# Gate arithmetic of a Mamba block with experts: moved between the two half scans of a step on VectorE

## Chip, cores and metric

One Trainium2 chip, one core of it. The metric is the time of one execution on the device in microseconds (us), the median over several runs. Lower is better.

## What is computed

Four sequences (batches) of 512 tokens with 128 features pass through a selective scan (Mamba) branch and then through a gated mixture of 8 experts. Cut to what matters here:

```python
h = _layernorm(x, axis=-1) * (1 + ca) + sa
# attention branch, per batch
x_conv = silu(causal_conv(x_main)); delta = softplus(delta_raw * dt_w + dt_b)
dA = exp(delta[..., None] * A)                       # (B, L, 256, 16)
dBx = (delta * x_conv)[..., None] * B_in[:, :, None, :]
h_t = dA_t * h_{t-1} + dBx_t                         # scan over the 512 tokens
y_t = einsum('bdn,bn->bd', h_t, C_t)                 # sum over the 16 states
y = (y + D * x_conv) * silu(z); x = x + ga * (y @ W_out)
# expert branch, per token
residuals = norm(x - x Vg_e Vg_e^T)                  # 8 experts
rw = softmax(-residuals); mask = (rw > 1/8) & top2(rw)
fw = rw * mask; w = fw / sum(fw)
out = x @ Wp^T + bp + sum_e w_e * (x @ We_e^T + be_e); x = x + gb * out
```

## The kernel before

The work is cut into 64 steps, step s being batch s // 16 and state s % 16. One step takes tiles of 128 x 512 in two halves (h = 0, 1: the 256 inner channels). ScalarE makes dA with an exponential (line 676), TensorE spreads the row of B over the partitions into one PSUM bank Bps (`spread_B`, lines 1277 and 1283), VectorE multiplies it with dx into PSUM tile Dps (`dbx_half`, line 938), VectorE scans each half (line 981), GpSimd multiplies both halves with C (line 559, tile prod), and TensorE sums the products over the states into Yps (`nsum`, lines 1265 and 1267). There is one Bps bank: TensorE may spread B for step s+2 once VectorE has made both halves of Dps for step s+1.

Each engine works through its instructions in order. The order of the pieces is one list, written by `plan()`: HEAD, then the 64 steps, each a piece "scan" and behind it all other pieces whose number in the tables FRONT, BACK, SUM, SPREAD and SETUP lies below s + 1, then TAIL. Every engine walks the list and issues its own part of each piece. For VectorE, "scan" of step s is: scan of half 0, scan of half 1, and then both halves of the product with B for step s+1.

The gate of batch q (0, 1, 2) stands among the steps of the next batch; that of batch 3 is in TAIL. Its VectorE pieces are

- "vec_ranka": two comparisons over pairs of experts, tiles lt and eq (lines 1157, 1158), 128x256 elements, inputs in SBUF
- "vec_gate1": the smallest residual rmin (line 1139). ScalarE waits for it for the exponentials ge ("act_gexp", line 895), and stands in order before its copy base ("act_base", line 918)
- "vec_rankb": rank (line 1166). It waits for GpSimd, which corrects lt by the ties in two instructions ("count_ties", lines 507 and 513), and these wait for eq
- "vec_gate2": a chain of eight small instructions gs, msk, keep, fw, sw, swz, rsw, w (lines 1171 to 1190). ScalarE waits for w before it weights the expert products (tile ew, line 909), and with that frees the PSUM banks G in which TensorE makes them (pieces "pe_c.." , lines 1469 and 1470).

"vec_y0" and "vec_y1" (tile y, line 1103) close a batch: they wait until TensorE has summed all 16 products of the batch.

The numbers put vec_ranka and vec_gate1 of batch 0 behind step 28 and the other two behind step 29; all four of batch 1 behind step 48, with vec_y0 and vec_y1 of batch 2 between the first two and the last two; vec_gate1 and vec_ranka of batch 2 behind step 60 and the other two behind step 61.

Of the kernel before, what the change touches and what calls it, by code (L numbers as in the profile page):

```python
# [16 lines left out]
ALU = mybir.AluOpType  # L17
# [10 lines left out]
NH = DI // P  # L28
# [121 lines left out]
]  # L150
SILUS = ("act_x0", "act_x1", "act_z0", "act_z1")
EXPS = ("first", "scan", "last", "act_rstd1", "act_rstd2", "act_exp0", "act_soft0", "act_soft1", "act_sqrt", "act_gexp")


def plan():

    placed = [(at, name, 0) for name, at in SETUP.items()]
    for q in range(NB - 1):
        placed += [(NS * (q + 1) + at, name, q) for name, at in BACK[q].items()]
    for q in range(1, NB):  # L160
        for i, (name, at) in enumerate(FRONT[q - 1].items()):
            at = NS * (q - 1) + at
            placed.append((at if at > 0 else 0.0001 * i, name, q))
    for s in range(NB * NS):
        if s < NB * NS - BEHIND:
            placed.append((s + SUM[s], "nsum", s))
        if s >= B_AHEAD:
            placed.append((s - B_AHEAD + SPREAD[s - B_AHEAD], "spread", s))
    placed.sort(key=lambda entry: entry[0])
    order, i = list(HEAD), 0  # L170
    for s in range(NB * NS):
        order.append(("scan", s))
        while i < len(placed) and placed[i][0] < s + 1:
            order.append(placed[i][1:])
            i += 1
    order += [("last", 0)] + [("nsum", s) for s in range(NB * NS - BEHIND, NB * NS)] + [entry[1:] for entry in placed[i:]]
    for name in TAIL:
        order.append(("pe_busy", name) if isinstance(name, int) else (name, NB - 1))


    pieces = ["vec_top"]
    for j in range(NT):
        for i in range(2):
            pieces += [f"pe_c{j}{i}", f"act_c{j}{i}"]
        pieces += [f"sum{j}"]
    unmasked = [(name, q) for q in range(NB, 2 * NB) for name in pieces + ["sum_s", "sum_g", "sum_x", "sp_out"]]
    return order, unmasked
# [23 lines left out]

def adaln_mamba_experts(nc, x, W_in, taps, smalls, W_x, W_out, We_Wp, be_bp, VgT, cT, wmod, eye, rows_dram, out):
    order, unmasked = plan()
    with ExitStack() as ctx:
        def sb(name, shape, dt=F32):
            return ctx.enter_context(nc.sbuf_tensor(name, shape, dt))

        def ps(name, shape):
            return ctx.enter_context(nc.psum_tensor(name, shape, F32))


        ND, NHB, NPB, NBK, NC = 4, 4, 4, 1, 5
# [154 lines left out]
        dA = sb("dA", [P, ND, NH, T])  # L377
        hs = sb("hs", [P, NHB, NH, T])
# [37 lines left out]
        Dps = ps("Dps", [P, NH, T])  # L416
# [239 lines left out]
        def _(act):  # L656
# [263 lines left out]
            for i, (name, q) in enumerate(order):  # L920
                piece(name, q)
                if name in SILUS and next(n for n, _ in order[i + 1:] if n in SILUS or n in EXPS) in EXPS:
                    act.preload_act_table_set("natural_log_exp_and_others")  # L923
# [6 lines left out]
        def _(vec):  # L930
            def dbx_half(s, h):

                q = s // NS
                vec.wait_ge(Bps_done, s + 1)
                vec.wait_ge(dx_ready, NH * q + h + 1)
                if s > 0:
                    vec.wait_ge(scan_done, NH * (s - 1) + h + 1)
                vec.tensor_tensor(Dps[:, h], dx[:, q % 2, h], Bps[:, s % NBK], ALU.mult).then_inc(dBx_ready, 1)  # L938
# [19 lines left out]
            def piece(name, q):  # L958
# [13 lines left out]
                elif name == "scan":  # L972
                    s = q
                    if s >= NHB:
                        vec.wait_ge(prod_ready, s - NHB + 1)
                    for h in range(NH):
                        if s == 0 and h == 1:
                            dbx_half(0, 1)
                        vec.wait_ge(dA_half if h == 0 else dA_ready, s + 1)
                        vec.wait_ge(dBx_ready, NH * s + h + 1)  # L980
                        vec.tensor_tensor_scan(hs[:, s % NHB, h], dA[:, s % ND, h], Dps[:, h], 0.0, ALU.mult, ALU.add  # L981
                                               ).then_inc(scan_done, 1)
                    if s < last_s:
                        dbx(s + 1)
                    if s >= SHARED_FROM:
# [30 lines left out]
                elif name in ("vec_taps0", "vec_taps1"):  # L1016
                    h = int(name[-1])
# [35 lines left out]
                elif name in ("vec_pre0", "vec_pre1"):  # L1053

                    h = int(name[-1])
# [8 lines left out]
                elif name in ("vec_w0", "vec_w1"):  # L1064

                    h = int(name[-1])
# [3 lines left out]
                elif name[:-1] == "soft_correct" and q == 0:  # L1070

                    h = int(name[-1])
# [7 lines left out]
                elif name[:-1] == "soft_add" and q == 0:  # L1080

                    h = int(name[-1])
# [13 lines left out]
                elif name in ("vec_y0", "vec_y1"):  # L1096

                    h = int(name[-1])
# [30 lines left out]
                elif name[:3] == "sq_" and q == NB - 1:  # L1129
                    j, i = int(name[-1]), "ab".index(name[4])  # L1130
# [88 lines left out]
                elif name in ("vec_half0", "vec_half1"):  # L1219

                    i = int(name[-1])
# [14 lines left out]
            for name, q in order:  # L1236
                piece(name, q)
            vec.wait_ge(flag_ready, 1)
            with vec.If(vec.value_load(flag[:, :]) == 0):
                for name, q in unmasked:  # L1240
                    piece(name, q)
# [294 lines left out]
```

## Time and profile before

| what | us |
|---|---|
| median of 3 runs | 318.6 |
| lowest and highest run | 317.61, 320.3 |
| the profiled execution | 318.71 |
| span of its profile (first to last instruction) | 316.9 |

The profile is that of one execution; its span and about 1.8 us around it make its time. PE is TensorE, PEld its weight loads, DVE VectorE, ACT ScalarE, POOL GpSimd. A row of a timeline has the start in us from the beginning of the span, the duration, the engine, the line of the kernel, the operation, tiles out<-in, and the count of instructions where like ones are merged (the duration is then from the start of the first to the end of the last). A bracket tells how long the engine was idle before, and what ended that. A float32 product with 512 columns counts as two MATMULs in the trace, so one nsum with its two halves is x4. On VectorE each instruction's end overlaps the start of the next by about 0.1 us, so spacings are taken from start to start.

### The profile page before, as it was taken

The numbers are of one execution on the slowest core, as the hardware profiler recorded it, in microseconds if no ns is written. First come the engines' busy times: TensorE is split into PE (matmuls) and PEld (weight loads), VectorE is DVE, ScalarE is ACT, GpSimd is POOL, SyncE is SP. The second block draws the span as 40 slices with busy tenths as digits, with TensorE's granted clock in tenths as the row PEclk, the third lists the DMA queues.
The fourth block names the chain that finished last, engine by engine and source line by source line (L and its number), as shares of the span: only waits on it lengthen the run. The fifth ranks groups of instructions, "written<-read, shape, count | busy, mean of one in ns | idle before, by whom it ended". The sixth has DMA issues, their size and how long they took to land.

```text
span 316.9 us, 4155 instructions
## 1 busy us (share of the span) xinstructions
PE 292.5 (92%) x864; PEld 136.6 (43%) x864; DVE 285.8 (90%) x456; ACT 237.9 (75%) x616; POOL 246.5 (78%) x176
## 2 busy tenths in 40 slices
PE   4997999999998999999998989999899999996994
PEld 4552444344434443344453424344434345443454
DVE  3569999999999999999999998999999999946792
ACT  2277769999989998878798999974966975542641
POOL 4005998999999999975999999995699997399000
PEclk9997699999999999999999989999999999999999
DMA  7605121033124222310110421232022131000101
GB/s 212 159 4 167 34 68 66 16 101 84 39 81 113 65 74 73 100 67 33 66 69 5 153 80 34 68 114 85 34 64 72 52 94 53 2 2 0 33 0 39
DMA packets 15001, 21.19 MB, mean 67 GB/s; under 512 B 1655, under 2 KB 6267, under 8 KB 14974
## 3 DMA queue, kind: packets, MB, share of 16 engines
q1 hardware_dynamic: 14678, 20.76, 22.0%
q8 instruction: 9, 0.15, 0.2%
q10 hardware_dynamic: 296, 0.13, 0.2%
q14 instruction: 18, 0.15, 0.2%
HBM read 19.71 MB, written 1.18 MB: 66 GB/s over the span
## 4 chain that ended last, share of the span: by engine, by line
issue 39%; PE 25%; DVE 22%; ACT 8%; POOL 3%; DMA 1%; ACTq 0%; DVEq 0%; POOLq 0%
DVE hs L981 8%; DVE Dps L938 6%; PE Yps L1267 4%; PE G L1359 3%; ACT dA L676 3%; POOL prod L559 2%; PE G L1435 2%; PE Bps L1277 2%; PE G L1470 1%; PE G L1345 1%; PE G L1479 1%; PE Yps L1265 1%; PE G L1367 1%; DVE xn L1014 1%; DMA taps<-in_taps 1%
## 5 line engine op out<-in xcount | busy, mean ns | idle before, releaser
L559 POOL TENSOR_TENSOR prod<-hs,C_sb 128x1024 f32<-128x1024 f32 (+1 forms) x64 | 147.7, 2320 | 19.3 <-DVE hs L981 19.0
L981 DVE TENSOR_TENSOR_SCAN hs<-dA,Dps 128x512 f32<-128x512 f32 x128 | 148.6, 1200 | 0.2
L1267 PE MATMUL Yps<-prod,ident 128*128 128x512 f32 x256 | 121.0, 602 | 1.8 <-POOL prod L559 1.4
L676 ACT ACTIVATE dA<-delta,A 128x511 f32<-128x511 f32 x128 | 83.4, 724 | 3.3 <-DVE delta L1085 2.7
L938 DVE TENSOR_TENSOR Dps<-dx,Bps 128x512 f32<-128x512 f32 x128 | 81.3, 679 | 2.6 <-PE Bps L1283 1.5
L1267 PEld LDWEIGHTS Yps<-prod,ident 128*128 128x128 f32 x256 | 48.5, 193 | 56.9 <-issue 49.1
L909 ACT ACTIVATE ew<-G,w 128x128 f32<-128x128 f32 x104 | 28.3, 432 | 16.4 <-PE G L1470 8.9
L1435 PE MATMUL G<-M,h2T 128*128 128x512 f32 x64 | 30.4, 592 | 0.0
L1283 PE MATMUL Bps<-bc,selB 96*128 96x512 bf16 x58 | 22.5, 387 | 4.8 <-DVE Dps L938 4.7
L1470 PE MATMUL G<-W,h2T 128*128 128x512 f32 x52 | 26.6, 591 | 0.0
L1359 PE MATMUL G<-hT,Wc 128*128 128x512 f32 (+3 forms) x56 | 25.9, 606 | 0.0
L493 POOL TENSOR_TENSOR dlog<-dlog,dw 128x512 f32<-128x512 f32 x7 | 9.3, 1327 | 16.6 <-DVE dlog L493 16.6
L1283 PEld LDWEIGHTS Bps<-bc,selB 96*128 96x128 bf16 x58 | 5.7, 98 | 28.3 <-DVE Dps L938 20.7
L1435 PEld LDWEIGHTS G<-M,h2T 128*128 128x128 f32 x64 | 12.1, 190 | 12.1 <-issue 10.7
L863 ACT ACTIVATE G<-G 128x128 f32<-128x128 f32 x48 | 12.5, 260 | 6.2 <-PE G L1435 6.2
L1359 PEld LDWEIGHTS G<-hT,Wc 128*128 128x128 f32 x56 | 10.9, 198 | 13.6 <-issue 13.5
L619 POOL TENSOR_TENSOR ew<-ew 128x512 f32<-128x512 f32 x12 | 15.7, 1306 | 0.0
L872 ACT ACTIVATE G<-G 128x128 f32<-128x128 f32 x48 | 12.4, 259 | 2.6 <-PE G L1435 2.6
L684 ACT ACTIVATE xn<-x_sb,shift,rstd 128x128 f32<-128x128 f32 x24 | 9.8, 480 | 3.3 <-POOL shift L591 3.3
L1470 PEld LDWEIGHTS G<-W,h2T 128*128 128x128 f32 x52 | 9.9, 191 | 5.5 <-issue 4.3
L923 ACT ACT_TABLE_LOAD x9 | 11.5, 1283 | 0.2
L1469 PE MATMUL G<-b9s,one 96*128 96x512 bf16 x26 | 9.9, 380 | 1.0 <-ACT ew L909 1.0
(202 smaller groups left out, 402.4 us busy)
## 6 DMA issues: line engine op xcount, KB each, us to landing
C_sb<-rows_dram SPq DMA_DIRECT2D x64, 256.0 KB, 3.1
x_sb<-in_x SPq DMA_DIRECT2D x4, 256.0 KB, 6.1
out<-x_sb SPq DMA_DIRECT2D x3, 256.0 KB, 2.4
W<-in_W SPq DMA_DIRECT2D x1, 576.0 KB, 7.4
Win<-in_W_in SPq DMA_DIRECT2D x1, 256.0 KB, 4.2
wm<-in_wmod SPq DMA_DIRECT2D x1, 256.0 KB, 4.5
ew<-in_VgT SPq DMA_DIRECT2D x1, 256.0 KB, 6.9
out<-x_sb SPq DMA_DIRECT2D x2, 128.0 KB, 2.5
```

The source lines that it names most:

```text
L559: pool.tensor_tensor(prod[:, s % NPB, 0:halves], hs[:, s % NHB, 0:halves], C_sb[:, s % NC].unsqueeze(1).to_broadcast([P, halves, T]), ALU. ...
L619: pool.tensor_tensor(ew[:, j, 0:4], ew[:, j, 0:4], ew[:, j, 4:8], ALU.add).then_inc(quad_ready, 1)
L676: act.activation(dA[:, s % ND, h, 1:T], delta[:, q % 2, h, 1:T], ACT.Exp, scale=A[:, h, n:n + 1]).then_inc(dA_half if h == 0 else dA_ready, 1)
L863: act.activation(g[:, e * P:(e + 1) * P], g[:, e * P:(e + 1) * P], ACT.Square, accum_out=r2[:, q, j, e:e + 1]).then_inc(sqa_some if e < NE ...
L909: act.activation(ew[:, j, 4 * i + e], c[:, e * P:(e + 1) * P], ACT.Identity, scale=w[:, j, 4 * i + e:4 * i + e + 1]).then_inc(ew_some if e ...
L938: vec.tensor_tensor(Dps[:, h], dx[:, q % 2, h], Bps[:, s % NBK], ALU.mult).then_inc(dBx_ready, 1)
L981: vec.tensor_tensor_scan(hs[:, s % NHB, h], dA[:, s % ND, h], Dps[:, h], 0.0, ALU.mult, ALU.add).then_inc(scan_done, 1)
L1267: mm = pe.matmul(Yps[:, h], ident[:, :], prod[:, s % NPB, h], start=False, stop=(n == NS - 1))
L1283: pe.matmul(Bps[:, s % NBK], selB[0:NR, n:n + 1].to_broadcast([NR, P]), bc[:, q % 2], start=True, stop=True).then_inc(Bps_done, 1)
L1359: mm = pe.matmul(g[:, i:], Wc[:, KC - 1 - i, h * P:(h + 1) * P], hT[:, q % 2, 0:T - i], start=(i == 0), stop=(i == KC - 1))
L1435: pe.matmul(g[:, :], h2T[:, q, j * P:(j + 1) * P], M[:, 4 * i:4 * i + 4].rearrange("p e i -> p (e i)"), start=True, stop=True).then_inc(ra ...
L1470: pe.matmul(c, h2T[:, q % NB, j * P:(j + 1) * P], W9[:, i * T:(i + 1) * T], start=False, stop=True).then_inc(c_done, 1)
```

## The change

The four pieces of the gate on VectorE are held back when the list is written, and go behind the first half of the next step's scan. For this "scan" is cut in two: "scan" is now only the scan of half 0 on VectorE, and a new piece "scan_rest" is the scan of half 1 and the products with B for the next step. No other engine has a part in "scan_rest"; all that it does for "scan" stays at "scan". TAIL is unchanged.

```diff
+BETWEEN = ("vec_ranka", "vec_gate1", "vec_rankb", "vec_gate2")
@@ plan()
-    order, i = list(HEAD), 0
+    order, i, between = list(HEAD), 0, []
     for s in range(NB * NS):
         order.append(("scan", s))
+        order += between
+        order.append(("scan_rest", s))
+        between = []
         while i < len(placed) and placed[i][0] < s + 1:
-            order.append(placed[i][1:])
+            (between if placed[i][1] in BETWEEN else order).append(placed[i][1:])
             i += 1
+    order += between
@@ vector engine
-                    for h in range(NH):
-                        if s == 0 and h == 1:
-                            dbx_half(0, 1)
-                        vec.wait_ge(dA_half if h == 0 else dA_ready, s + 1)
-                        vec.wait_ge(dBx_ready, NH * s + h + 1)
-                        vec.tensor_tensor_scan(hs[:, s % NHB, h], dA[:, s % ND, h], Dps[:, h], 0.0, ALU.mult, ALU.add
-                                               ).then_inc(scan_done, 1)
+                    vec.wait_ge(dA_half, s + 1)
+                    vec.wait_ge(dBx_ready, NH * s + 1)
+                    vec.tensor_tensor_scan(hs[:, s % NHB, 0], dA[:, s % ND, 0], Dps[:, 0], 0.0, ALU.mult, ALU.add
+                                           ).then_inc(scan_done, 1)
+                elif name == "scan_rest":
+                    s = q
+                    if s == 0:
+                        dbx_half(0, 1)
+                    vec.wait_ge(dA_ready, s + 1)
+                    vec.wait_ge(dBx_ready, NH * s + 2)
+                    vec.tensor_tensor_scan(hs[:, s % NHB, 1], dA[:, s % ND, 1], Dps[:, 1], 0.0, ALU.mult, ALU.add
+                                           ).then_inc(scan_done, 1)
                     if s < last_s:
                         dbx(s + 1)
```

VectorE's order at the gate of batch 1, before, from the products with B of step 49 on (the scans of step 48 stand ahead of them; hs is the scan, Dps the product with B):

```order
L938 TENSOR_TENSOR Dps<-dx,Bps 128x512 x2
L1157 TENSOR_TENSOR lt<-r 128x256
L1158 TENSOR_TENSOR eq<-r 128x256
L1139 TENSOR_REDUCE rmin<-res 128x4
L1103 TENSOR_TENSOR y<-zz,Yps 128x512 x2
L1166 TENSOR_REDUCE rank<-lt 128x32
L1171 TENSOR_REDUCE gs<-ge 128x4
L1173 SCALAR_TENSOR_TENSOR msk<-ge,gs 128x32
```

The same place on VectorE now (its lines are some 10 higher):

```order
L943 TENSOR_TENSOR Dps<-dx,Bps 128x512 x2
L1113 TENSOR_TENSOR y<-zz,Yps 128x512 x2
L983 SCALAR_TENSOR_TENSOR hs<-dA,Dps 128x512
L1167 TENSOR_TENSOR lt<-r 128x256
L1168 TENSOR_TENSOR eq<-r 128x256
L1149 TENSOR_REDUCE rmin<-res 128x4
L1176 TENSOR_REDUCE rank<-lt 128x32
L1181 TENSOR_REDUCE gs<-ge 128x4
L1183 SCALAR_TENSOR_TENSOR msk<-ge,gs 128x32
```

The gate has gone behind y as well as behind the half scan of step 49, and only rmin is left between eq and rank. VectorE's order at the gate of batch 2, before, from the products with B of step 61 on:

```order
L938 TENSOR_TENSOR Dps<-dx,Bps 128x512 x2
L1139 TENSOR_REDUCE rmin<-res 128x4
L1157 TENSOR_TENSOR lt<-r 128x256
L1158 TENSOR_TENSOR eq<-r 128x256
L981 SCALAR_TENSOR_TENSOR hs<-dA,Dps 128x512 x2
L938 TENSOR_TENSOR Dps<-dx,Bps 128x512 x2
L1166 TENSOR_REDUCE rank<-lt 128x32
L1171 TENSOR_REDUCE gs<-ge 128x4
```

The same place on VectorE now:

```order
L943 TENSOR_TENSOR Dps<-dx,Bps 128x512 x2
L983 SCALAR_TENSOR_TENSOR hs<-dA,Dps 128x512
L1149 TENSOR_REDUCE rmin<-res 128x4
L1167 TENSOR_TENSOR lt<-r 128x256
L1168 TENSOR_TENSOR eq<-r 128x256
L991 SCALAR_TENSOR_TENSOR hs<-dA,Dps 128x512
L943 TENSOR_TENSOR Dps<-dx,Bps 128x512 x2
L983 SCALAR_TENSOR_TENSOR hs<-dA,Dps 128x512
L1176 TENSOR_REDUCE rank<-lt 128x32
L1181 TENSOR_REDUCE gs<-ge 128x4
```

Both parts of the gate have moved back by one half scan. Batch 0 is cut in the same way at steps 29 and 30. The order on TensorE, ScalarE, GpSimd and SyncE is the same before and now.

## Rows read from the trace of the kernel before

**Rows 1.** Page, part 1: busy time and share of the span.
```profile
PE 292.5 (92%) x864; PEld 136.6 (43%) x864; DVE 285.8 (90%) x456; ACT 237.9 (75%) x616; POOL 246.5 (78%) x176
```
**Rows 2.** Waits, VectorE, 60 to 280 us (total us, times, longest).
```profile
DVE rest L1049 <- ACT bc L812: 0.4, 1, 0.4
```
**Rows 3.** One line's instructions: VectorE's lt and msk, durations in ns.
```profile
L1157 DVE TENSOR_TENSOR lt<-r x4: 427/1047/1612, 138.7 to 300.5; 128x256 f32<-128x256 f32 x4
...
L1173 DVE SCALAR_TENSOR_TENSOR msk<-ge,gs x4: 191/520/849, 143.6 to 303.1; 128x32 f32<-128x32 f32 x4
```
**Rows 4.** Timeline, gate of batch 2, VectorE and GpSimd.
```profile
261.10 4.82 POOL L559 TENSOR_TENSOR prod<-hs,C_sb 128x1024 f32<-128x1024 f32 x2
...
264.67 1.53 DVE L1157 TENSOR_TENSOR lt<-r 128x256 f32<-128x256 f32 x1
...
266.12 0.41 DVE L1158 TENSOR_TENSOR eq<-r 128x256 f32<-128x256 f32 x1
...
266.46 2.32 DVE L981 TENSOR_TENSOR_SCAN hs<-dA,Dps 128x512 f32<-128x512 f32 x2
...
267.43 0.72 POOL L513 TENSOR_TENSOR lt<-lt,eq 128x256 f32<-128x256 f32 x1
268.70 1.26 DVE L938 TENSOR_TENSOR Dps<-dx,Bps 128x512 f32<-128x512 f32 x2
268.86 2.35 POOL L559 TENSOR_TENSOR prod<-hs,C_sb 128x1024 f32<-128x1024 f32 x1 [0.71 <-DVE hs L981]
...
270.41 0.85 DVE L1173 SCALAR_TENSOR_TENSOR msk<-ge,gs 128x32 f32<-128x32 f32 x1
```
**Rows 5.** Timeline, TensorE behind the gate of batch 2 and at the last step.
```profile
271.27 1.98 PE L1267 MATMUL Yps<-prod,ident 128*128 128x512 f32 x4 [0.29 <-POOL prod L559]
...
279.71 1.95 PE L1267 MATMUL Yps<-prod,ident 128*128 128x512 f32 x4 [0.43 <-DVE prod L990]
```
**Rows 6.** Timeline, gate of batch 0, VectorE and GpSimd.
```profile
138.69 0.56 DVE L1157 TENSOR_TENSOR lt<-r 128x256 f32<-128x256 f32 x1
...
142.00 2.35 POOL L559 TENSOR_TENSOR prod<-hs,C_sb 128x1024 f32<-128x1024 f32 x1 [0.37 <-DVE hs L981]
...
143.55 0.85 DVE L1173 SCALAR_TENSOR_TENSOR msk<-ge,gs 128x32 f32<-128x32 f32 x1
```
**Rows 7.** Timeline of 145 to 192 us: TensorE, and VectorE's one wait.
```profile
154.74 1.98 PE L1267 MATMUL Yps<-prod,ident 128*128 128x512 f32 x4 [0.71 <-POOL prod L559]
...
185.89 1.39 PE L1336 MATMUL G<-ident,xn 128*128 128x128 f32 x4 [1.27 <-ACT xn L684]
187.11 3.40 PE L1267 MATMUL Yps<-prod,ident 128*128 128x512 f32 x4
...
190.95 1.30 DVE L938 TENSOR_TENSOR Dps<-dx,Bps 128x512 f32<-128x512 f32 x2 [1.52 <-PE Bps L1283]
```
**Rows 8.** Timeline, gate of batch 1, VectorE and TensorE.
```profile
213.74 3.60 PE L1267 MATMUL Yps<-prod,ident 128*128 128x512 f32 x8
...
216.30 1.61 DVE L1157 TENSOR_TENSOR lt<-r 128x256 f32<-128x256 f32 x1
...
217.84 0.41 DVE L1158 TENSOR_TENSOR eq<-r 128x256 f32<-128x256 f32 x1
...
218.27 1.27 DVE L1103 TENSOR_TENSOR y<-zz,Yps 128x512 f32<-128x512 f32 x2
...
219.90 0.42 DVE L1166 TENSOR_REDUCE rank<-lt 128x32 f32<-128x256 f32 x1 [0.36 <-POOL lt L513]
...
221.81 2.33 DVE L981 TENSOR_TENSOR_SCAN hs<-dA,Dps 128x512 f32<-128x512 f32 x2
...
223.17 0.39 PE L1469 MATMUL G<-b9s,one 96*128 96x512 bf16 x1 [1.04 <-ACT ew L909]
...
226.42 0.38 PE L1283 MATMUL Bps<-bc,selB 96*128 96x512 bf16 x1
227.47 1.27 DVE L938 TENSOR_TENSOR Dps<-dx,Bps 128x512 f32<-128x512 f32 x2
```

## Prediction

> **What bounds the kernel now.** I read the page first: TensorE is busy 92% and VectorE 90% of the span [rows 1], so neither share says who is late. Then the instructions by line, then the timeline of each gate on all engines. The reader is to see two things. First, VectorE hardly ever waits between 60 and 280 us: one wait of 1.52 us for a row of B [rows 7], one of 0.36 us for the ties [rows 8] and one of 0.4 us for ScalarE [rows 2] are all that the view of its waits lists. Second, the same instruction has very different lengths. Two comparisons of the same shape stand side by side at batch 2, lt with 1.53 us and eq with 0.41 us [rows 4], and lt takes from 0.43 to 1.61 us, msk from 0.19 to 0.85 us over the four batches [rows 3]. VectorE loses time inside instructions, not between them.
>
> What the long ones have in common is GpSimd. At batch 2 two products of GpSimd run until 261.10 + 4.82 = 265.92 us; lt starts at 264.67 and eq can only start at 266.12. msk starts at 270.41 while a product runs until 268.86 + 2.35 = 271.21 us, and ends at 271.26 [rows 4]. At batch 0 msk ends at 144.40, the product at 144.35 [rows 6]. rank reads one SBUF tensor and takes 0.42 us [rows 8]; lt and msk read two. The Trainium skill, "SBUF — State Buffer", section "Who interferes with whom", has the rule: a VectorE instruction with two SBUF inputs and a GpSimd instruction that reads SBUF exclude each other, whoever started first keeps the port to its end. By it the length goes with the place and the move can remove it. If the lengths belonged to the instructions, the move would carry them along; that is rival C below.
>
> **The change part by part.** Nothing is added or removed: the same instructions, waits and DMAs, in another order on VectorE alone. GpSimd's product of step s starts when scan half 1 is done and takes 2.35 us. Behind the scan come Dps (268.70 - 266.46 = 2.24 us for a pair of scans, so 1.12 a half; Dps pair to the next instruction 1.18). The gate met the last 2.35 - 1.18, some 1.2 us of the product; behind one more half scan (1.12) it meets nearly none of it, where GpSimd started on time.
>
> *Batch 2.* lt had 1.53 - 0.43 = 1.10 us of blocking, msk 0.85 - 0.19 = 0.66 [rows 3, 4]. lt would now start at 264.67 + 1.12 = 265.79, and the product ends at 265.92, so eq stays at about 266.13: all 1.10 is saved. The ties on GpSimd end where they did (267.43 + 0.72 = 268.15), the product follows at once instead of 268.86 and ends at 270.5; msk at 270.42 meets 0.1 us of it. VectorE saves 1.1 + 0.6 = 1.7 us. That is more than reaches the end, as TensorE is next: behind the gate it waited 0.29 us for the product and, before the sum of the last step, 0.43 us for VectorE's half product [rows 5]. Two sums follow each other by 3.60 - 1.88 = 1.72 us (the x8 row, of two sums, less the 1.88 that one lasts) [rows 8], so each wait really holds 0.16 us more. TensorE comes earlier by 0.29 + 0.43 + 0.32 = 1.04 us, and its other work between is back to back. From there the tail hangs on TensorE. **-1.0 us**; bounds 0 (TensorE keeps its pace) and -1.7.
>
> *Batch 0.* Likewise lt saves 0.56 - 0.43 = 0.13. But the ties wait for eq, which comes some 1.0 us later (a half scan less the 0.13), and GpSimd, which was free for its next product at 142.00 - 0.37 = 141.63 [rows 6], is now free at about 142.6 and ends it at 145.0; msk, which now starts at about 144.5, still loses 0.5 us. In all VectorE gains 0.13 + 0.66 - 0.5, roughly 0.3 to 0.5 us, and w comes 0.7 us later (1.12 less this gain), which delays ScalarE's weighting and the banks behind it. TensorE had 0.71 us of slack before 154.74, where it waited for GpSimd [rows 7]; a delay of 0.7 just fills that. What follows to 190 us on TensorE and ScalarE stays in place, and there VectorE waits 1.52 us for TensorE [rows 7]: it gets there earlier and waits longer. **0**; bounds -0.5 (the chain moves with VectorE) and +0.7 (with w).
>
> *Batch 1.* Here the list has y between the two parts, and the change moves the gate behind it. Three terms. (a) y would start at 216.30, but the sum it needs ends at 213.74 + 3.60 = 217.34 [rows 8]: a new wait of 1.04 us that the blocked lt had covered (216.30 + 1.54 + 0.43 = 218.27). (b) lt saves its 1.61 - 0.43 = 1.18 us. (c) From the start of eq to that of rank are 219.90 - 217.84 = 2.06 us, set by the two tie instructions on GpSimd. In that gap y did 1.19 us of work; now only rmin stands there, so the wait of 0.36 us grows by 1.19 to 1.55. Sum: 1.04 - 1.18 + 1.19 = +1.05 us. Nothing of the gate is hidden by y any more, and what is queued behind the waiting rank is the whole chain up to w, then scan half 1 of step 49, for which GpSimd waits too.
>
> A fourth term hangs on w. The 1.05 us, and the half scan of 1.12 that w now has ahead of it, move w by 2.17 us. TensorE already waited for a bank that ScalarE frees behind w (at 223.17) [rows 8]; it issues three expert products and then the row of B for step 51, at 226.42 + 2.17 = 228.59, done 0.38 later at 228.97. VectorE wants it at 227.47 + 1.05 = 228.52. It waits 0.45 to 0.5 us more. **+1.5 us**; bounds +0.5 (if TensorE's sum for y is there earlier) and +2.7 (if lt is still blocked).
>
> No later slack takes this back: VectorE has no wait from step 51 to the end of batch 2's gate.
>
> Sum: 0 + 1.5 - 1.0 = +0.5 us on the profiled execution of 318.71, thus 319.2; that execution is 0.1 above the median of 318.6, so the forecast is 319.1. A measurement here can tell about 1%, some 3.2 us; this is no change that it could tell.
>
> **The rivals.**
>
> A, TensorE's clock falls at batch 1 (slower). The granted clock fell once in this region: after TensorE had waited 1.27 us and then done transposes fed piecemeal, its sum at 187.11 took 3.40 us instead of 1.88, the lower of the two levels (1.2 for 2.4 GHz), and cost VectorE the wait of 1.52 us [rows 7]. The change makes TensorE wait longer behind the gate of batch 1: one wait of 1.04 us [rows 8] becomes 1.04 + 2.17 = 3.2 us, with one expert product in its midst. It decides if the clock falls there, since the row of B for step 51 stands right behind: three expert products at half speed add some 1.5 to 1.8 us before it. 319.1 + 1.7 = 320.8. Against it: a wait of 1.04 us there did not make it fall. The Trainium skill, "TensorE: Matmul & The Clock Gate", Part 1, says that the moment of a change is not tied to the kernel's start and varies by run; by that this may differ between executions, and no row here shows it.
>
> B, the gains stay and the losses don't (faster). If the fall of the clock at 187 us goes, as VectorE's and TensorE's instructions meet otherwise, the wait of 1.52 us goes and batch 0's 0.4 us is kept: 319.1 - 1.9 = 317.2. If besides y found its sum ready, all blocking 0.8 + 1.2 + 1.7 = 3.7 us would be won: 315.0. Against it: nothing in the order makes TensorE's sum earlier.
>
> C, the lengths move along, because they don't come from GpSimd. Then batch 2 gives 0, batch 0 nothing, batch 1 loses 1.5 + 1.2 = 2.7 us: 318.6 + 2.7 = 321.3. Against it: the ends of products match the ends of blocking within 0.3 us in all three rows that show both [rows 4, 6].
>
> **How the numbers follow.** The forecast (within about 1 us of 319.1) 0.60; A 0.17; B 0.15, of it 0.04 with all of the blocking; C 0.08. The range leaves out the outer parts of B and C: 317.1 to 321.2. Over 1% faster is below 315.4: 0.04. Over 1% slower is above 321.8: A together with a growth of the batch 1 waits, or C with a clock fall, 0.06. The rest, 0.90, is within 1%.
>
> **What would show it.** In the profile of the changed kernel: lt at batches 1 and 2 at 0.43 to 0.6 us; msk at batch 0 still above 0.5 us, at batch 2 below 0.4; a new wait of y for TensorE of about 1.0 us at batch 1; rank's wait for GpSimd there of about 1.5 us; the wait of Dps for TensorE at step 51 of about 0.5 us; the wait at 190 us grown to nearly 2 us; TensorE without a wait before the last sum. The prediction is wrong if batch 1 costs VectorE nothing (y's sum was ready), if lt keeps its 1.6 us, or if TensorE takes over the whole 1.7 us of batch 2.

## The result: slower by 1.6%, and the profile after

The changed kernel takes 324.7 us (median of 6 runs, 323.36 to 325.73) against 320.06 for the kernel before in the same comparison (6 runs, 317.61 to 322.8): a ratio of 1.0157, interval 1.0125 to 1.0189. The forecast was 319.1 us with a range of 317.1 to 321.2. Forecast and range missed it, and so did every rival. Of the 5.6 us between forecast and result, 1.5 are the kernel before itself, whose median was 318.6 us in the 3 runs that the forecast started from; the change was forecast at +0.5 us and measured at +4.6. Medians are over all runs, while ratios leave out runs that took over 1.5% more than the fastest run of the same kernel (in the later comparisons 14 of 73 runs of the kernel before, and none of any other). The profiled execution took 324.24 us, its span 322.3.

Page of the changed kernel, part 1, against [rows 1]:

```profile
PE 295.6 (92%) x864; PEld 137.7 (43%) x864; DVE 284.8 (88%) x456; ACT 238.4 (74%) x616; POOL 246.5 (76%) x176
```

VectorE is busy 1.0 us less, so the blocking did shrink; TensorE is busy 3.1 us more with the same 864 instructions, so its clock was lower somewhere. The lengths of lt and msk, against [rows 3] (min/median/max in ns):

```profile
L1167 DVE TENSOR_TENSOR lt<-r x4: 398/408/427, 139.7 to 306.1; 128x256 f32<-128x256 f32 x4
...
L1183 DVE SCALAR_TENSOR_TENSOR msk<-ge,gs x4: 191/316/1324, 144.4 to 308.7; 128x32 f32<-128x32 f32 x4
```

lt, which took up to 1.61 us, takes 0.40 to 0.43 everywhere. msk has a new longest, 1.32 us. VectorE's waits in 60 to 290 us, of which [rows 2] had one line (that view ended at 280, so y and x_sb of the tail are new here only by the window):

```profile
DVE Dps L943 <- PE Bps L1293: 4.1, 4, 2.0
DVE x_sb L1125 <- PE G L1425: 3.6, 1, 3.6
DVE y L1113 <- PE Yps L1277: 3.2, 2, 2.2
DVE rank L1176 <- POOL lt L518: 1.5, 1, 1.5
DVE rest L1059 <- ACT bc L817: 0.4, 1, 0.4
```

I followed the same instruction in both timelines; the difference of its starts tells where time was lost. The last column is what was added since the row above.

| instruction | before, us | after, us | difference | added |
|---|---|---|---|---|
| scan half 0 of step 48 | 212.88 | 212.38 | -0.50 | -0.50 |
| Dps behind step 49 (batch 1's gate is over) | 224.06 | 224.62 | +0.56 | +1.06 |
| Dps behind step 50 (for step 51) | 227.47 | 230.16 | +2.69 | +2.13 |
| Dps behind step 60 | 263.40 | 266.11 | +2.71 | 0 |
| Dps behind step 62 (batch 2's gate is over) | 274.68 | 276.74 | +2.06 | -0.65 |
| y, first half | 281.70 | 283.86 | +2.16 | +0.10 |
| first transpose of xn in the tail (TensorE) | 289.33 | 292.56 | +3.23 | +1.07 |
| first expert product of the tail (TensorE) | 298.94 | 304.57 | +5.63 | +2.40 |

So there are three places: batch 0's gate -0.5 (0.04 of it was there before the first moved instruction), batch 1's gate and what follows +3.2, batch 2's -0.65; and then a tail that costs 3.5 us.

*Batch 0*, VectorE: msk, and every wait for a row of B up to batch 1's gate, where [rows 7] had the one of 1.52 us.

```profile
144.45 0.44 DVE L1183 SCALAR_TENSOR_TENSOR msk<-ge,gs 128x32 f32<-128x32 f32 x1
...
147.19 1.27 DVE L943 TENSOR_TENSOR Dps<-dx,Bps 128x512 f32<-128x512 f32 x2
...
151.10 1.29 DVE L943 TENSOR_TENSOR Dps<-dx,Bps 128x512 f32<-128x512 f32 x2 [0.41 <-PE Bps L1293]
...
190.06 1.29 DVE L943 TENSOR_TENSOR Dps<-dx,Bps 128x512 f32<-128x512 f32 x2 [1.11 <-PE Bps L1293]
...
194.09 1.29 DVE L943 TENSOR_TENSOR Dps<-dx,Bps 128x512 f32<-128x512 f32 x2 [0.51 <-PE Bps L1293]
```

*Batch 1*, VectorE, to be read beside [rows 8]:

```profile
216.87 1.28 DVE L1113 TENSOR_TENSOR y<-zz,Yps 128x512 f32<-128x512 f32 x2 [0.98 <-PE Yps L1277]
...
219.20 0.40 DVE L1167 TENSOR_TENSOR lt<-r 128x256 f32<-128x256 f32 x1
...
221.58 0.42 DVE L1176 TENSOR_REDUCE rank<-lt 128x32 f32<-128x256 f32 x1 [1.55 <-POOL lt L518]
...
224.62 1.27 DVE L943 TENSOR_TENSOR Dps<-dx,Bps 128x512 f32<-128x512 f32 x2
...
230.16 1.29 DVE L943 TENSOR_TENSOR Dps<-dx,Bps 128x512 f32<-128x512 f32 x2 [2.04 <-PE Bps L1293]
```

and TensorE there:

```profile
221.52 0.39 PE L1479 MATMUL G<-b9s,one 96*128 96x512 bf16 x1 [0.99 <-ACT base L923]
221.75 1.02 PE L1480 MATMUL G<-W,h2T 128*128 128x512 f32 x2
224.85 0.61 PE L1479 MATMUL G<-b9s,one 96*128 96x512 bf16 x1 [2.07 <-ACT ew L914]
225.25 1.91 PE L1480 MATMUL G<-W,h2T 128*128 128x512 f32 x2
...
229.74 0.38 PE L1293 MATMUL Bps<-bc,selB 96*128 96x512 bf16 x1
```

The two waits are the forecast ones. But behind them the same pair of products takes 1.91 instead of 1.02 us. TensorE needs 229.74 - 224.85 = 4.89 us from the bank to the row of B, where it needed 226.42 - 223.17 = 3.25: 1.64 us more, and VectorE waits 2.04 us instead of about 0.4.

*Batch 2*, VectorE and GpSimd, to be read beside [rows 4]:

```profile
268.49 0.42 DVE L1167 TENSOR_TENSOR lt<-r 128x256 f32<-128x256 f32 x1
...
271.48 1.21 DVE L983 TENSOR_TENSOR_SCAN hs<-dA,Dps 128x512 f32<-128x512 f32 x1
...
273.12 1.32 DVE L1183 SCALAR_TENSOR_TENSOR msk<-ge,gs 128x32 f32<-128x32 f32 x1
...
270.82 3.58 POOL L564 TENSOR_TENSOR prod<-hs,C_sb 128x1024 f32<-128x1024 f32 x2
```

The x2 of GpSimd is the whole product of step 61 and, at once behind it, the half product of step 62: for the last two steps GpSimd makes only half 0, and VectorE the other half. That half product needs nothing but scan half 0, which is done just ahead of the gate. It ends at 270.82 + 3.58 = 274.40; msk ends at 273.12 + 1.32 = 274.44.

*The tail*, VectorE, GpSimd and TensorE of the kernel before:

```profile
288.83 3.01 DVE L1014 TENSOR_SCALAR xn<-x_sb,mv,rstd 128x128 f32<-128x128 f32 x4
...
289.00 1.31 POOL L634 TENSOR_TENSOR acc<-acc,base 128x512 f32<-128x512 f32 x1
...
289.33 0.30 PE L1336 MATMUL G<-ident,xn 128*128 128x128 f32 x1 [1.13 <-DVE xn L1014]
...
292.07 7.04 PE L1435 MATMUL G<-M,h2T 128*128 128x512 f32 x16
```

and of the changed one:

```profile
290.99 4.23 DVE L1024 TENSOR_SCALAR xn<-x_sb,mv,rstd 128x128 f32<-128x128 f32 x4
...
291.07 1.26 POOL L639 TENSOR_TENSOR acc<-acc,base 128x512 f32<-128x512 f32 x1
...
292.56 0.49 PE L1346 MATMUL G<-ident,xn 128*128 128x128 f32 x2 [2.21 <-DVE xn L1024]
...
295.54 9.20 PE L1445 MATMUL G<-M,h2T 128*128 128x512 f32 x16
```

Four xn stand against GpSimd's sums of batch 2. Before, the first xn began 0.17 us ahead of the sum with base and got through; now it begins 0.08 us ahead, and TensorE gets its first result only behind the end of that sum, 291.07 + 1.26 = 292.33. TensorE waits 2.21 us instead of 1.13, and the residual products take 9.20 instead of 7.04 us. Windows of TensorE (length, busy, count, granted clock as a share of 2.4 GHz, DMA share, GB/s), first of the changed kernel, then of the one before:

```profile
224.00:228.00 4.00, 3.15 (x5) 0.60 0.00 0
293.00:299.50 6.50, 4.76 (x8) 0.51 0.14 40
```

```profile
288.00:292.00 4.00, 1.18 (x5) 1.00 0.00 0
292.00:299.00 7.00, 7.00 (x18) 1.00 0.13 37
```

Two new stretches lie at or near 0.5, which is the 1.2 GHz level; the kernel before ran this part of its tail at 2.4 GHz.

Where the lead of xn went can be read from what stands ahead of it. Two lengths are the same in both: from the first y to the first xn 7.13 us, and from the end of GpSimd's last product to its sum with base 9.99 us. What differs is y against that product. Before:

```profile
277.75 1.26 POOL L559 TENSOR_TENSOR prod<-hs,C_sb 128x512 f32<-128x512 f32 x1 [2.75 <-DVE hs L981]
...
281.70 1.29 DVE L1103 TENSOR_TENSOR y<-zz,Yps 128x512 f32<-128x512 f32 x2 [2.14 <-PE Yps L1267]
```

and after:

```profile
276.98 0.39 PE L1479 MATMUL G<-b9s,one 96*128 96x512 bf16 x1 [0.69 <-ACT ew L914]
...
279.81 1.27 POOL L564 TENSOR_TENSOR prod<-hs,C_sb 128x512 f32<-128x512 f32 x1 [5.42 <-DVE hs L983]
280.22 3.59 PE L1277 MATMUL Yps<-prod,ident 128*128 128x512 f32 x8
...
283.86 0.69 DVE L1113 TENSOR_TENSOR y<-zz,Yps 128x512 f32<-128x512 f32 x1 [2.22 <-PE Yps L1277]
```

With w late, TensorE waits 0.69 us for ew, and its last two sums, which stood apart before ([rows 5]: the last one waited 0.43 us for VectorE's product), run as one block. y comes 283.86 - 281.08 = 2.78 us behind the product in place of 281.70 - 279.01 = 2.69: these 0.09 us are the lead that xn lost. The experiments below bear it out. In all nine profiles with rank, mask and weights of batch 2 between the half scans (the changed kernel, experiments 1 to 4, 6, 7, 9, 10) y comes 2.77 or 2.78 us behind the product and TensorE waited 0.52 to 0.70 us for ew; in the four with these where they were (the kernel before, experiments 5, 8, 11) it is 2.68 or 2.69 us, without that wait.

### The profile page after: what moved, and what is told of

Read it like the earlier page. It is cut to its first block, busy times and chain, and to the rows that moved or that the text cites. A ratio compares the mean times of both kernels' runs of the same rounds, so it can differ in the third digit from the quotient of the medians.

```text
span 322.3 us, 4155 instructions
## 1 busy us (share of the span) xinstructions
PE 295.6 (92%) x864; PEld 137.7 (43%) x864; DVE 284.8 (88%) x456; ACT 238.4 (74%) x616; POOL 246.5 (76%) x176
## 3 DMA queue, kind: packets, MB, share of 16 engines
HBM read 19.71 MB, written 1.18 MB: 65 GB/s over the span
## 4 chain that ended last, share of the span: by engine, by line
issue 40%; PE 28%; DVE 21%; ACT 7%; POOL 1%; DMA 1%; ACTq 0%; DVEq 0%; POOLq 0%
DVE Dps L943 6%; DVE hs L983 5%; PE G L1480 4%; PE Yps L1277 4%; PE G L1369 3%; PE G L1445 3%; DVE hs L991 3%; ACT dA L681 2%; PE Bps L1287 2%; DVE xn L1024 1%; PE G L1479 1%; PE G L1377 1%; PE G L1355 1%; PE G L1489 1%; PE Yps L1275 1%
## 5 line engine op out<-in xcount | busy, mean ns | idle before, releaser
L983 DVE TENSOR_TENSOR_SCAN hs<-dA,Dps 128x512 f32<-128x512 f32 x64 | 77.5, 1211 | 0.1
L991 DVE TENSOR_TENSOR_SCAN hs<-dA,Dps 128x512 f32<-128x512 f32 x64 | 76.5, 1195 | 0.1
L1445 PE MATMUL G<-M,h2T 128*128 128x512 f32 x64 | 32.6, 629 | 0.0
L1480 PE MATMUL G<-W,h2T 128*128 128x512 f32 x52 | 27.9, 617 | 0.0
L1445 PEld LDWEIGHTS G<-M,h2T 128*128 128x128 f32 x64 | 13.0, 205 | 13.4 <-issue 11.4
```

The lines of the kernel that those rows point to most:

```text
L983: vec.tensor_tensor_scan(hs[:, s % NHB, 0], dA[:, s % ND, 0], Dps[:, 0], 0.0, ALU.mult, ALU.add).then_inc(scan_done, 1)
L991: vec.tensor_tensor_scan(hs[:, s % NHB, 1], dA[:, s % ND, 1], Dps[:, 1], 0.0, ALU.mult, ALU.add).then_inc(scan_done, 1)
L1445: pe.matmul(g[:, :], h2T[:, q, j * P:(j + 1) * P], M[:, 4 * i:4 * i + 4].rearrange("p e i -> p (e i)"), start=True, stop=True).then_inc(ra ...
L1480: pe.matmul(c, h2T[:, q % NB, j * P:(j + 1) * P], W9[:, i * T:(i + 1) * T], start=False, stop=True).then_inc(c_done, 1)
```

## The experiments

All are edits of the changed kernel, except the one that starts from the kernel before. Three comparisons were made, with medians of the kernel before of 319.93, 320.78 and 319.85 us; ratios are to the kernel before in the same comparison, round by round, so they can differ by some tenths of a per cent from the quotient of two medians; differences between two experiments are no better than that. "GpSimd waits" is this edit, which makes GpSimd's first sum of batch 2 wait until all four xn are done; it takes the collision out of the tail and leaves the rest:

```diff
                     pool.wait_ge(pair_ready, NT * (turn(q) + 1))
+                    if q == NB - 2:
+                        pool.wait_ge(xn_some, NT)
                     if turn(q) > 0:
```

**1. Batch 1's gate as before.**

```diff
-(between if placed[i][1] in BETWEEN else order)
+(between if placed[i][1] in BETWEEN and placed[i][2] != 1 else order)
```

> The changed kernel, but the gate of batch 1 stands where it stood before; batches 0 and 2 stay between the half scans. Theory (the loss is made at batch 1, by y ahead of the gate, and by what hangs on it): the wait of y, the wait of 1.5 us for the ties and the wait of 2.0 us for the row of B of step 51 are gone, VectorE reaches the last row of B some 1 us earlier than before the change; 319 us, or 320 to 322 if xn at the end still meets GpSimd's sums and TensorE's clock falls there. Rival (the two other gates or the cut of the scan into two pieces cost the time): still 323 to 325 us.

Measured: 321.3 us (8 runs), ratio 1.0062 [1.0036, 1.0089]. lt of batch 1 takes 1.62 us again, rank waits 0.36, and Dps has no wait there. Against the 1.0157 of the full change this gives back 0.95%, 3.0 us; the table above has 1.06 + 2.13 = 3.2. What is left, with batches 0 and 2 moved alone, is still not faster than before: xn at 287.82 took 4.23 us, beside a sum at 287.90.

**2. y between the halves too,** ahead of rank as it stood before.

```diff
-(between if placed[i][1] in BETWEEN else order)
+(between if placed[i][1] in BETWEEN or placed[i][1:] in (("vec_y0", 2), ("vec_y1", 2)) else order)
```

> The changed kernel, with vec_y0 and vec_y1 of batch 2 moved between the half scans as well, so that they stand again between rmin and rank of batch 1. Theory (order of y against the gate): y finds its sum ready, the ties are made beside y, rank waits under 0.4 us, w comes as early as before the change, and TensorE's clock does not fall at batch 1; against the changed kernel 1.05 + 1.1 + 0.5 + 1.5 = 4.2 us less up to the end of the scans. 320.5 us if the end is as in the changed kernel, 317.5 if xn there is not blocked. Rival (a gate between half scans delays GpSimd's product and w, wherever y is): 323 us or more.

Measured: 320.77 us (12 runs), ratio 1.0034 [1.0011, 1.0057]. VectorE at batch 1:

```profile
217.19 0.49 DVE L1167 TENSOR_TENSOR lt<-r 128x256 f32<-128x256 f32 x1
...
218.04 1.27 DVE L1113 TENSOR_TENSOR y<-zz,Yps 128x512 f32<-128x512 f32 x2
219.67 0.42 DVE L1176 TENSOR_REDUCE rank<-lt 128x32 f32<-128x256 f32 x1 [0.36 <-POOL lt L518]
...
226.61 1.29 DVE L943 TENSOR_TENSOR Dps<-dx,Bps 128x512 f32<-128x512 f32 x2 [0.40 <-PE Bps L1293]
```

Both new waits are gone, lt stays short, and the clock from 221 to 227 us is 1.00. So it is y's place ahead of the ties that costs batch 1 its time, not the place between the halves. The tail is that of the changed kernel: the four xn take 4.22 us, and the residual products 9.49.

**3. TensorE kept busy at batch 1.** One expert product of batch 1 is computed three times into its own bank, in the time in which TensorE would wait for ew.

```diff
-                    pe.matmul(c, one3[:, :], b9s[:, i * T:(i + 1) * T], start=True, stop=False)
-                    pe.matmul(c, h2T[:, q % NB, j * P:(j + 1) * P], W9[:, i * T:(i + 1) * T], start=False, stop=True
-                              ).then_inc(c_done, 1)
+                    for _ in range(3 if (q, j, i) == (1, 1, 0) else 1):
+                        pe.matmul(c, one3[:, :], b9s[:, i * T:(i + 1) * T], start=True, stop=False)
+                        mm = pe.matmul(c, h2T[:, q % NB, j * P:(j + 1) * P], W9[:, i * T:(i + 1) * T], start=False, stop=True)
+                    mm.then_inc(c_done, 1)
```

> The changed kernel, but TensorE computes one expert product of batch 1 (the first half-tile of token block 1) three times in place of once into the same bank, which fills the time in which it waits for w; the result is the same. Theory (half of the wait of 2.0 us for the row of B of step 51 is the fallen clock): the granted clock stays 1.00 from 221 to 229 us, the wait shrinks to 0.5 us, and the time falls by 1.5 us to 323.2 (plus or minus what the end does). Rival (the wait comes from the banks that ScalarE frees late, the clock adds nothing): wait still about 2 us, time 324.7.

Measured: 322.39 us (6 runs), ratio 1.0099 [1.0067, 1.0132]. TensorE's windows:

```profile
221.00:225.00 4.00, 3.26 (x9) 1.00 0.00 0
225.00:229.00 4.00, 4.00 (x16) 1.00 0.08 30
```

The clock holds, and the wait of Dps is 0.40 us instead of 2.04. That is the clock's price by itself: 1.64 us in the trace. The ratios differ by 0.58%, 1.9 us, but their intervals just touch, so that figure is rough. The late w alone costs the 0.4, as computed.

**4. GpSimd waits in the tail.** The edit above, alone.

> The changed kernel, but GpSimd's last four sums of batch 2 (sum_s, sum_b, sum_g, sum_x) wait until VectorE has written the four tiles xn of the last batch. Theory (xn is blocked by GpSimd's sums, and TensorE, fed late, loses its clock): the four xn take 1.2 to 1.6 us in place of 4.2, TensorE's 16 products behind them 7.0 us in place of 9.2; 324.7 - 2.8 - 2.2 = 319.7, up to 322 if the clock falls there for another reason. Rival (xn is slow by itself or TensorE's clock falls at the end because of the earlier fall at batch 1): xn unchanged, 324 to 325 us.

Measured: 320.5 us (12 runs), ratio 1.0024 [0.9997, 1.0052]. VectorE and TensorE:

```profile
291.29 1.16 DVE L1026 TENSOR_SCALAR xn<-x_sb,mv,rstd 128x128 f32<-128x128 f32 x4
...
291.79 0.49 PE L1348 MATMUL G<-ident,xn 128*128 128x128 f32 x2 [1.13 <-DVE xn L1026]
...
292.98 7.11 PE L1447 MATMUL G<-M,h2T 128*128 128x512 f32 x16
```

xn is free at 1.16 us and the residual products run at 2.4 GHz. The tail's collision is worth 1.33% or 4.3 us of the changed kernel, with batch 1's losses untouched (Dps still waits 2.08 us). Not all of it need be the tail: this execution had no fall of the clock at 187 us either.

**5. The same wait in the kernel before.**

> The kernel before the change, with the one edit that GpSimd's last sums of batch 2 wait for the four xn of the last batch. Before the change the four xn took 3.01 us, 1.8 more than the 1.2 us that they take unblocked, and TensorE's clock did not fall. Theory (blocking by GpSimd's sums is there before the change too, only shorter): xn 1.2 us, 318.2 us, 1.8 below the kernel before. Rival (only the changed kernel suffers, the wait adds nothing here): within 0.5 us of the kernel before.

Measured: 318.26 us (12 runs), ratio 0.996 [0.9925, 0.9996]; xn 1.17 instead of 3.01 us. The kernel before has some of the collision too, but it loses less to it than the changed one: 0.4% by the ratio (the interval reaches 0.75%, or 2.4 us) against 1.33%.

**6. More filler products on TensorE in the tail,** in place of the removed collision.

```diff
-"vec_x2", "act_rstd2", 6, "norm2",
+"vec_x2", "act_rstd2", 14, "norm2",
```

> The changed kernel with 14 in place of 6 idle matmuls of TensorE between the last batch's output product and its transposes; they fill some 1.7 of the 2.2 us in which it waits for xn. GpSimd stays as it is, so xn stays blocked. Theory (of the 3.2 us lost at the end 1.2 are the block and 2.2 the clock that falls for lack of work): xn 4.2 us as before, the granted clock stays 1.00, the 16 products behind take 7.0 us in place of 9.2, time 322.5. Rival (the clock falls for another reason, or the filler only delays the transposes): 9.2 us and 324.7 or more.

Measured: 323.27 us (12 runs), ratio 1.0091 [1.0057, 1.0125]. TensorE waits 0.49 us for xn instead of 2.21, and the clock is 1.00 from 292 to 296 us, but 0.57 from 296 to 300: it fell later, not never, and the residual products took 8.73 us instead of 9.20. A partial result. It shows that TensorE's idleness there has a part in it, and that filler ahead of the first transpose does not cover the later gaps of 0.88 and 1.01 us, which blocked xn instructions leave.

**7. Only rank, mask and weights of batch 2 moved.**

```diff
-(between if placed[i][1] in BETWEEN else order)
+(between if placed[i][1:] in (("vec_rankb", 2), ("vec_gate2", 2)) else order)
```

> The kernel before, with nothing moved but rank, mask and weights of batch 2, which go between the halves of step 62; GpSimd's sums as they were. Theory (msk meets GpSimd's product of half 0 of step 62, w comes 1.5 us late, TensorE waits for it, y of the last batch slips behind, and xn then starts behind GpSimd's sum in place of ahead of it): msk above 1.0 us, xn 4.2 us in place of 3.0, TensorE's clock may fall behind it; 320.3 + 0.5 + 1.2 = 322 us, 324 with the fall. Rival (the loss at the end of the changed kernel comes from batch 1's 2 us shift): xn 3.0 us and 320.5 us.

Measured: 322.41 us (12 runs), ratio 1.0094 [1.0071, 1.0118]. VectorE, then GpSimd:

```profile
271.82 0.95 DVE L1183 SCALAR_TENSOR_TENSOR msk<-ge,gs 128x32 f32<-128x32 f32 x1
...
289.32 4.22 DVE L1024 TENSOR_SCALAR xn<-x_sb,mv,rstd 128x128 f32<-128x128 f32 x4
```

```profile
289.40 1.26 POOL L639 TENSOR_TENSOR acc<-acc,base 128x512 f32<-128x512 f32 x1
```

This smallest part of the change is enough for most of the loss in the tail: xn begins 0.08 us ahead of the sum, TensorE's first transpose waits 2.21 us, and the first expert product of the tail stands at 302.32, 3.38 us later than before. Of these 0.30 were there from the first steps on, ahead of anything moved. From the first y to that product this execution loses 2.9 us, the changed kernel 3.5; the residual products take 8.64 us here.

**8. Only batch 1 moved, and GpSimd waits.**

```diff
-(between if placed[i][1] in BETWEEN else order)
+(between if placed[i][1] in BETWEEN and placed[i][2] == 1 else order)
```

> Only the gate of batch 1 between the half scans, batches 0 and 2 as before, y of batch 2 ahead of the gate as in the changed kernel, GpSimd's last sums behind xn. Theory (batch 1 alone costs 1.05 + 0.5 + 1.5, and does not need the other batches for it): 318.3 + 3.1 = 321.4 us, with the waits of y (1.0), rank (1.5) and Dps at step 51 (2.0) all there. Rival (batch 1 costs only with batch 0's shift in front of it): below 319.5 us.

Measured: 321.57 us (12 runs), ratio 1.0045 [1.001, 1.0079]. Against experiment 5 batch 1's move costs 0.85%, 2.7 us. y waits 1.75 us here, and Dps 2.08. In the three executions with y ahead of the gate in which the clock did not fall at 187 us (experiments 3, 4 and this) y waits 1.74 or 1.75 us, in the two in which it fell (the changed kernel, experiment 6) 0.98 or 0.97: at this wait TensorE sets the pace, and what VectorE gains ahead of it is lost in it. The profiled execution, at 323.52 the slowest of its twelve, had one more fall of the clock from about 296.0 to 299.5 us with a free xn, so not every fall comes from the collision. Over all profiles: with the first xn blocked (the changed kernel, experiments 1, 2, 3, 6, 7) the clock fell at the transposes or within 1 us behind them in six of six; with free xn (experiments 4, 5, 8 to 11) in one of six.

**9 to 11. Versions meant to be faster than both,** each with GpSimd waiting: experiment 1 (batches 0 and 2 moved), experiment 2 (all moved, y too), and experiment 2 with rank, mask and weights of batch 2 left behind the products with B:

```diff
-(between if placed[i][1] in BETWEEN else order)
+(between if placed[i][1] in BETWEEN and placed[i][1:] not in (("vec_rankb", 2), ("vec_gate2", 2)) or placed[i][1:] in (("vec_y0", 2), ("vec_y1", 2)) else order)
```

> Batches 0 and 2 between the half scans, batch 1 where it was before, and GpSimd's last sums behind xn, so that the end is the same as in e6 (the kernel before with that same wait, 318.3 us). Theory (batches 0 and 2 gain, 0.5 each): 317.3 us. Rival (they gain nothing, all of the gain of e8 is the end and y): 318.3 us.

> Both mends on the changed kernel: y of batch 2 between the half scans too, and GpSimd's last sums of batch 2 behind the four xn. Theory (the two causes are separate and add): 320.8 of the first alone less 3 to 4 us at the end = 317 us, some 3 below the kernel before. Rival (the wait of GpSimd moves its sums into the path of the end, or the clock falls elsewhere): 319 us or more.

> As e8, but rank, mask and weights of batch 2 stand behind the products with B again, as before the change; its comparisons stay between the half scans. Theory (between the halves of step 62 they meet GpSimd's product of the half 0 of that step, which starts just then, and w comes late for TensorE's expert products): w of batch 2 comes 1 us earlier, TensorE no longer waits 0.69 us for it, 0.3 to 0.7 us below e8. Rival (place makes no difference there, as msk is blocked in either): same as e8 within 0.2 us.

Measured, in that order: 315.79 us (6 runs in two clusters, 314.4 to 314.7 and 316.8 to 318.2), ratio 0.9884 [0.9829, 0.994]; 316.55 us (6 runs), ratio 0.985 [0.9801, 0.9899]; 315.67 us (6 runs), ratio 0.9823 [0.9774, 0.9872]. All beat both kernels. The third puts w of batch 2 at 270.82 us instead of 272.19 of the second, while msk is blocked as before (1.20 and 1.32 us); y comes only 0.34 us earlier, and 0.14 of this was there ahead of that gate. Their intervals overlap, so which of the three is best is not settled. That moving the gate can gain is: experiment 5 ran in the same comparison as the last two and differs from the second by the moved gate and y alone; the second is 1.7 us ahead of it by the medians, 1.1% by the ratios, and their intervals don't overlap.

## Why the prediction was wrong, step by step

- **Batch 0 (forecast 0, bounds -0.5 to +0.7):** in range, at its lower end. msk took 0.44 us, below the 0.5 that was forecast as the least, and VectorE gained 0.6 at the gate (Dps behind it at 147.19 instead of 147.82). The wait at 151.10 took most of that back. Another 0.4 us came between 171 and 182 us, where the kernel before took 2.36 and 2.45 us from a pair of scans to Dps instead of 2.24, too little for the view of waits to list. "The wait at 190 us grown to nearly 2 us" came as two, 1.11 and 0.51 us, 1.62 together where 1.52 stood, so the second gain was kept.
- **Batch 1, terms (a) to (c) (+1.05):** right in mechanism and size. y waited 0.98 (1.04), lt took 0.40 (0.43), rank waited 1.55 (1.55); sum +1.06.
- **Batch 1, the fourth term (+0.45 to 0.5):** right for a clock that holds (0.40 with TensorE kept busy), but it was 2.13. Rival A came true with its own price (1.64, forecast 1.5 to 1.8). The step that failed is to have left the clock's 1.64 us out of the sum, as a rival with a chance of 0.17. I held against it that a wait of 1.04 us had not made the clock fall; the forecast itself had that wait growing to 3.2 us, and the one row with a fall [rows 7] stood behind a wait of 1.27 us. It fell in all four profiles with y ahead of the gate and TensorE left to wait: the changed kernel and experiments 4, 6 and 8.
- **Batch 2 (-1.0, VectorE -1.7):** mis-sized: VectorE gained 0.65. lt gave its 1.1, but msk lost 1.13 us instead of 0.1. "Behind one more half scan it meets nearly none of it" holds where GpSimd waits for both halves; at step 62 its half product waits for half 0 only, and moving the gate behind that half put it right on the product. w came late by it, and with it TensorE.
- **"From there the tail hangs on TensorE":** this step failed outright, and no rival covered it. TensorE's last sums did run back to back, but because TensorE was late behind w, not because VectorE was early, and the chain then passes over VectorE again: y, x_sb, xn. y came 0.09 us later against GpSimd's sums (+2.16, the sums +2.07), and the lead of xn over the sum with base shrank from 0.17 to 0.08 us. It cost 1.1 us of blocking and 2.2 us of half clock behind it. In the profile before, the four xn with 3.01 us (the second and fourth took 1.29 and 1.28, the others 0.35 and 0.33) stood there to be read, and the rows were of the same kind as the ones that I had explained at the gates.
- **Rival C** (lengths belong to the instructions) is refuted: lt takes 0.40 to 0.43 us in all four places, and 1.62 again where it is put back (experiment 1). **Rival B** did not come about here; a part of the gains it lists is there to be had in the last three versions (1.7 us between experiment 5 and the second of them, where B lists 3.7).

The sum in hindsight: -0.50 + 1.06 + 0.4 + 1.7 (clock, batch 1) - 0.65 + 0.1 + 1.07 + 2.40 = +5.6, of which the predicted terms alone (-0.50, +1.06, +0.4, -0.65) would be +0.3. The span grew by 5.4.

The Trainium skill, "SBUF — State Buffer", section "Who interferes with whom", counts tensor_scalar among the operations that can take the port pair shared with GpSimd for a whole instruction, whoever issues first. This case's trace agrees: xn is a TENSOR_SCALAR with 1.16 us for four when GpSimd is held off, and 3.01 or 4.23 us beside its sums. I had used that section for the gate and not asked it of the tail.

What stays open: how much of the lower clock in the tail the collision causes, as it came once without it; why the clock's fall at 187 us is absent from the profiled executions of experiments 3, 4, 8 and of two of the last three versions, though nothing ahead of it was edited in experiments 3 and 4; and why the kernel before itself ranges from 317.6 to 323.5 us. Of its 73 later runs the 16 above 322 us had a mean clock of 0.970 to 0.977 (one 0.936) and 53 of the others 0.978 to 0.984, which would fit a fall that comes in some executions; but four runs near 320 us had 0.971 too, and none of all these has a trace.

## What to carry to other kernels

When VectorE and GpSimd block each other, moving an instruction does not remove the collision, it moves the whole schedule against GpSimd's: go through every later instruction that collides, up to the end, and ask for each how much lead it has now; a lead of a tenth of a microsecond is a term of the sum with two ends. Price each new wait of TensorE twice, once as a wait and once with the work behind it at the lower clock, and put the second into the sum, not among the unlikely rivals, when a wait of no more than that length is followed by a lower clock anywhere in the same profile. And where an engine fills its wait with other work (y between the two parts of the gate), keep that work in the gap when the gate moves.

## What the hardware showed that I had not expected

- A start 0.08 us ahead in the trace need not be ahead: in the six profiles where the first xn begins 0.07 or 0.08 us before GpSimd's sum (changed kernel, experiments 1, 2, 3, 6, 7) the four xn took 4.22 or 4.23 us, with 0.17 us 3.01, and without a GpSimd instruction beside them 1.16 or 1.17. In those six xn begins just as GpSimd's sum ahead of that one ends; in the kernel before it begins 0.09 us earlier than that. Which of the two counts was not tested. In experiment 4 msk and GpSimd's half product both start at 273.48, and there msk got through in 0.19 us and keep behind it took 1.26: within 0.1 us the starts do not tell who wins.
- A fall of TensorE's clock followed waits of 0.99 and 2.07 us with 1.25 us of products between them (221.52 to 222.77), and in the tail one wait of 2.21 us with two transposes behind it (the clock is 1.00 from 292 to 293 us and 0.51 from 293 on). The kernel before kept 2.4 GHz through 288 to 292 us, in which TensorE was busy for 1.18 us of 4. The Trainium skill, "TensorE: Matmul & The Clock Gate", Part 1, ties the clock to how busy the engine has been recently; experiment 3 agrees (1.00 with TensorE busy for 3.26 us of 4 in the place where the clock fell otherwise), and the kernel before shows that one idle stretch alone does not decide it.
- A SCALAR_TENSOR_TENSOR of 128x32 elements, 0.19 us when free, was held up to 1.32 us, and ended within 0.05 us of the GpSimd product's end in the kernel before at batches 0 and 2 and in the changed kernel at batch 2.
